# Four chained graph layers on one core: one head of the last layer turned by VectorE and placed through DRAM

## The chip, the cores and the metric

One core of a Trainium2 chip runs the whole program in one launch. The metric is the device time of that launch in microseconds (us); lower is better. The kernel before takes 1550.33 us in the median of three runs (1548.39 to 1551.59). Engines are named as in the profile: PE is TensorE (matmul), PEld its weight load, DVE VectorE, ACT ScalarE, POOL GpSimd, SP SyncE, which here issues nearly all DMAs.

## What is computed

Eight batches of 1024 nodes with 128 features pass through four layers, each followed by a residual addition and a row normalisation. Layer 0 is attention of `x W` with itself over a graph, layer 1 a chain of three graph convolutions, layer 2 a graph convolution with two dense layers and batch norms, layer 3 attention with four heads. Cut to what matters here:

```python
def _L2_gnn_ref(features, A, W1, b1, g1, be1, W2, b2, g2, be2):
    ...
    h = relu(batchnorm(x @ W1.T + b1, g1, be1))      # 256 wide
    out = h @ W2.T + b2
    out = batchnorm(out, g2, be2)

def _L3_gnn_ref(h, W, adj):
    B, N, IN_DIM, OUT_DIM, H = (2, 2048, 128, 128, 4)   # taken from h: here 8, 1024, 128, 128, 4
    qkv = (h @ W).reshape(Bn, Nn, 3, H, HEAD_DIM).transpose(2, 0, 3, 1, 4)
    q, k, v = (qkv[0], qkv[1], qkv[2])
    mask = where(adj == 0, -inf, 0.0)
    scores = einsum('bhid,bhjd->bhij', q, k) / sqrt(HEAD_DIM) + mask
    attn = softmax(scores, axis=-1)
    out = einsum('bhij,bhjd->bhid', attn, v)
x = layernorm(x + _L2_gnn_ref(x, adj, ...))
x = layernorm(x + _L3_gnn_ref(x, L3_gnn_W, adj))
```

## The kernel before, in words

**Layer 3** (`layer3`) handles one graph (batch) after another. A graph is 32 steps: four pairs of row blocks, in each pair four heads, for each head the two row blocks of 128 rows. A step turns one head's scores of 128 rows against 1024 columns into attention weights. There is no scheduler: each engine has its own program, and `walk` calls that engine's `step(at, st)` for every step, with `at(st + 2)` or `at(st - 8)` naming a step ahead or behind. The order on an engine is the order of the calls in its `step`; semaphores join the engines.

- PE: `turn` (L1438) transposes the 128x1024 exponentials `e_s` of step st in eight 128x128 blocks into PSUM `pE0`, `pE1`; `scores` (L1455) makes the scores of step st+3 into `pS`; `attend` (L1469) multiplies the turned weights `et` of the pair behind with V into `pV`, two of the eight column tiles at each of the steps 0, 2, 4, 6 (`ATTEND`); `prepare` (L1423 to L1430) makes x turned, K, Q and V of the graph after, at the steps in `PREP`.
- DVE: `row_min` (L1576) adds the mask to the scores of step st+2 and takes the row minimum, into one of four buffers of `e_s`; `evacuate` (L1585) copies `pE1` of step st to `et`; `finish` (L1591 to L1606) scales by the row sum and adds x, `statistics` is the row norm's; `prepare` (L1568) makes the low part of K and Q.
- ACT: `exponential` (L1524) of step st+1; `evacuate` (L1532) copies `pE0`, and in two of eight steps (`BOTH`) also `pE1` (L1536); `copy_sum`; `prepare` makes the high parts.
- SP: K and Q, each split into a high and a low part (`hi_s`, `lo_s`, heads stacked over the partitions), are laid out anew so that each head fills 128 partitions four times 32: `stack_k` at step 14 (L1324, 16 transfers of 128 KB), `stack_q` at steps 22 and 31 (L1328, 16 of 64 KB each), and `store` (L1361) writes finished rows at every eighth step.

All of SP's DMAs go through one queue, in the order of its program, and a wait of SP holds up everything behind it.

**Layer 2** (`layer2_graph`, `layer2_output`). The first part of `layer2_output` makes `out` graph by graph: ACT rectifies (L1173) the 256 hidden features into `r_f`, ACT (L1176) and DVE (L1215) round them to `r_hi`, DVE takes the rest `r_lo` (L1217), PE multiplies (L1152) three products `w_hi r_hi`, `w_hi r_lo`, `w_lo r_hi` for each of two halves and two feature blocks (12 in all), ACT adds the bias (L1185), DVE takes statistics (L1226).

## Time and profile before

| | |
|---|---|
| median of three runs | 1550.33 us (1548.39 to 1551.59) |
| the profiled execution | 1547.39 us |
| its span in the profile | 1545.6 us |
| granted PE clock, mean | 0.963 |
| PE busy | 1415.1 us (92%) |
| DVE busy | 1052.1 us (68%) |
| ACT busy | 926.6 us (60%) |
| DMA queue 1 (SP's) | 39456 packets, 46.89 MB, 12.4% of 16 engines |

The span runs from the program's first instruction to its last; the execution's own time is 1.8 us more. Busy shares are means over stages with different limits. Layer 2's output runs from 863 us, layer 3 from about 960 us to the end.

### The profile page before, as it was taken

What the parts mean: (1) busy time and instruction counts of PE and PEld (TensorE: products, weight loads), DVE (VectorE), ACT (ScalarE), POOL (GpSimd) and SP (SyncE); (2) the same over time, 40 slices, a digit from 0 to 9 for tenths busy, and PEclk for the clock granted to TensorE, in tenths of its full rate; (3) what the DMA queues carried; (4) which work ended last, traced back from release to release, by engine and by line L of the source; (5) the groups of instructions that cost most, each with busy time, mean ns of one, the idle gap of its engine ahead of it and who ended that gap; (6) DMA issues with size and microseconds to landing.
All of it is one profiled execution on the core that took longest, in us unless ns stands there. A gap on an engine that the chain in (4) does not pass through costs nothing. (4 is left out here: it accounts for less than half of the span.)

```text
span 1545.6 us, 28123 instructions
## 1 busy us (share of the span) xinstructions
PE 1415.1 (92%) x9396; PEld 1106.4 (72%) x9396; DVE 1052.1 (68%) x2145; ACT 926.6 (60%) x1682; POOL 267.7 (17%) x406
## 2 busy tenths in 40 slices
PE   5999999979999999999499653899999999999997
PEld 3788888858888888888388432666666666666665
DVE  5988888933341242331477774789888898889897
ACT  3666666642141142321423766789888998889896
POOL 1244434310010010100360013011111111111112
PEclk9999999999999999999799875899999999999999
DMA  7000000000000000000000000342332223231310
GB/s 221 1 1 1 0 0 0 0 25 1 1 0 0 0 0 0 0 0 0 13 1 1 0 0 19 91 92 61 81 71 64 63 66 73 53 84 41 89 39 15
DMA packets 39940, 48.98 MB, mean 32 GB/s; under 512 B 8480, under 2 KB 26272, under 8 KB 39840
## 3 DMA queue, kind: packets, MB, share of 16 engines
q1 hardware_dynamic: 39456, 46.89, 12.4%
q8 instruction: 59, 0.97, 0.3%
q10 hardware_dynamic: 384, 0.79, 0.2%
q14 instruction: 41, 0.34, 0.1%
HBM read 9.90 MB, written 4.19 MB: 9 GB/s over the span
## 5 line engine op out<-in xcount | busy, mean ns | idle before, releaser
L1576 DVE CUSTOM_DVE_ANT_0 l_e_s<-l_pS,keep_neg_a 128x1024 f32<-128x1024 f32 x256 | 311.8, 1218 | 30.2 <-PE l_pS L1455 24.5
L1524 ACT ACTIVATE l_e_s<-l_e_s,l_rmin 128x1024 f32<-128x1024 f32 x256 | 296.5, 1158 | 16.2 <-DVE l_rmin L1576 15.7
L1438 PEld LDWEIGHTS l_pE<-keep_ident,l_e_s 128*128 128x128 f32 x2048 | 221.3, 141 | 97.5 <-issue 83.0
L1438 PE MATMUL l_pE<-keep_ident,l_e_s 128*128 128x128 f32 x2048 | 279.5, 279 | 7.8 <-issue 2.3
L679 PE MATMUL l_ps<-graph_a2t,l_n_hi 128*128 128x512 f32 x512 | 201.0, 393 | 4.8 <-DVE l_n_lo L802 4.8
L679 PE MATMUL l_ps<-graph_a2t,l_n_lo 128*128 128x512 f32 x512 | 200.2, 391 | 0.0
L1455 PE MATMUL l_pS<-l_k,l_q 128*128 128x512 f32 x512 | 192.3, 457 | 8.0 <-DMA l_q<-l_lo_s 8.0
L1532 ACT COPY l_et<-l_pE 128x512 f32<-128x512 f32 x256 | 148.8, 581 | 32.5 <-PE l_pE L1438 30.3
L1585 DVE COPY l_et<-l_pE 128x512 f32<-128x512 f32 x192 | 132.0, 688 | 16.0 <-PE l_pE L1438 15.2
L1469 PE MATMUL l_pV<-l_et,l_v_n 128*32 128x256 f32 x2048 | 136.4, 385 | 0.0
L140 POOL TENSOR_TENSOR l_ln_ve<-l_ln_mv,l_ln_consts 128x2 f32<-128x2 f32 x64 | 12.8, 200 | 675.0 <-DVE l_ln_mv L127 675.0
L423 ACT ACTIVATE l_e_s<-l_e_s,l_rmin 128x1024 f32<-128x1024 f32 x64 | 73.8, 1152 | 86.8 <-DVE l_rmin L523 86.6
L372 PE MATMUL l_pV<-l_et,l_h_n 128*128 128x256 f32 x512 | 120.9, 379 | 1.7 <-DVE l_y L537 1.7
L679 PEld LDWEIGHTS l_ps<-graph_a2t,l_n_hi 128*128 128x128 f32 x512 | 96.7, 189 | 24.7 <-issue 5.0
L809 DVE TENSOR_TENSOR l_f_lo<-l_ps,l_f_hi 128x512 fp32r<-128x512 f32 x48 | 32.6, 691 | 116.0 <-ACT l_f_hi L761 116.0
L679 PEld LDWEIGHTS l_ps<-graph_a2t,l_n_lo 128*128 128x128 f32 x512 | 96.8, 189 | 19.8
L372 PEld LDWEIGHTS l_pV<-l_et,l_h_n 128*128 128x128 f32 x512 | 96.8, 190 | 17.0 <-issue 2.1
L1469 PEld LDWEIGHTS l_pV<-l_et,l_v_n 128*32 128x32 f32 x2048 | 53.7, 109 | 61.7 <-issue 38.0
L1455 PEld LDWEIGHTS l_pS<-l_k,l_q 128*128 128x128 f32 x512 | 80.6, 193 | 22.4 <-issue 18.9
L761 ACT ACTIVATE l_f_hi<-l_ps 128x512 fp32r<-128x512 f32 x48 | 27.9, 595 | 107.0 <-PE l_ps L679 106.8
L511 DVE TENSOR_TENSOR l_t_s<-l_pS,keep_neg_a 128x1024 f32<-128x1024 f32 x64 | 78.0, 1219 | 18.0 <-PE l_pS L359 17.8
L523 DVE CUSTOM_DVE_ANT_0 l_e_s<-l_e_s,l_t_s 128x1024 f32<-128x1024 f32 x64 | 78.9, 1233 | 0.2 <-DVE l_e_s L518 0.2
(225 smaller groups left out, 2581.4 us busy)
## 6 DMA issues: line engine op xcount, KB each, us to landing
l_q<-l_hi_s SPq DMA_DIRECT2D x128, 64.0 KB, 2.0
l_q<-l_lo_s SPq DMA_DIRECT2D x124, 64.0 KB, 2.0
l_k<-l_hi_s SPq DMA_DIRECT2D x56, 128.0 KB, 2.4
l_k<-l_lo_s SPq DMA_DIRECT2D x56, 128.0 KB, 2.4
keep_x_all<-in_x SPq DMA_DIRECT2D x8, 512.0 KB, 7.0
l_a_f<-in_adj SPq DMA_DIRECT2D x8, 512.0 KB, 10.4
out_x<-l_y SPq DMA_DIRECT2D x32, 128.0 KB, 1.8
l_k<-l_k SPq DMA_DIRECT2D x12, 128.0 KB, 2.8
```

Source lines behind the costliest of these rows:

```text
L372: last = nc.tensor.matmul(pV[:, 0, :], h_n[par][:, j, :], et[ib % 2][:, j, :], start=j == 0, stop=j == NT - 1)
L423: nc.scalar.activation(e_s[:, st % 4, :], e_s[:, st % 4, :], ACT.Exp, bias=rmin[:, st:st + 1], scale=-1.0, accum_out=rsum[:, st:st + 1]).t ...
L511: nc.vector.tensor_tensor(t_s[:, st % 4, :], pS[st % 2][:].rearrange("p a b -> p (a b)"), keep.neg_a[:, st, :], ALU.mult).then_inc(s["t_do ...
L523: nc.vector.tensor_tensor_reduce(out=e_s[:, st % 4, :], in0=e_s[:, st % 4, :], in1=t_s[:, st % 4, :], scale=1.0, scalar=3e38, op0=ALU.add, ...
L679: last = nc.tensor.matmul(bank(job)[:], v[:, at:at + P], keep.a2t[:, t, n * BANK:(n + 1) * BANK], start=t == 0 and k == 0, stop=t == NT - ...
L1438: last = nc.tensor.transpose(pE[k][:, j * P:(j + 1) * P], e_s[:, st % 4, (4 * k + j) * P:(4 * k + j + 1) * P], keep.ident[:])
L1455: last = nc.tensor.matmul(pS[st % 2][:, k, :], q4[:, h, at:at + P], k4[par][:, h, k * BANK:(k + 1) * BANK], start=True, stop=True)
L1469: last = nc.tensor.matmul(pV[h * HD:(h + 1) * HD, :], v_n[par][:, j, h * HD:(h + 1) * HD], et[ib % 2][:, h, j, :], start=j == 0, stop=j == ...
L1524: nc.scalar.activation(e_s[:, st % 4, :], e_s[:, st % 4, :], ACT.Exp, bias=rmin[:, st:st + 1], scale=-1.0, accum_out=rsum[:, st // 8, st % ...
L1532: nc.scalar.copy(et[ib % 2][:, h, 0:4, i2 * P:(i2 + 1) * P], pE[0][:].rearrange("p (j i) -> p j i", i=P))\
L1576: nc.vector.tensor_tensor_reduce(out=e_s[:, st % 4, :], in0=pS[st % 2][:].rearrange("p a b -> p (a b)"), in1=keep.neg_a[:, 2 * ib + i2, :] ...
L1585: nc.vector.tensor_copy(et[ib % 2][:, h, 4:8, i2 * P:(i2 + 1) * P], pE[1][:].rearrange("p (j i) -> p j i", i=P))\
```

## The change

- In each eight steps of layer 3 the two steps of head 0 (steps 0 and 1 of the pair, `BY_VECTOR`) are no longer turned by PE. DVE transposes their 128x1024 exponentials in 32x32 blocks into one buffer `e_t` (`turn`). SP (`move_turned`) writes `e_t` to DRAM (`e_turned`, 512 KB), once for each step; after the second it waits for that transfer and issues four loads of 32 partitions (256 KB each) that put the blocks in place (`et_blocks`). PE's `attend` waits for them (`et_in`). The next turning by DVE waits until the transfer out of `e_t` has landed (`e_t_out`).
- The copies of the other six steps are shared anew: ACT takes `pE0` of all and `pE1` of three, DVE `pE1` of three. `ATTEND` becomes four tiles at step 1, two at 4, two at 6.
- K and Q go through DRAM: two transfers of 512 KB (`stage`), a wait, then four loads for K (512 KB each) and four for each half of Q (256 KB each), in place of 16 + 32. SP's calls of `move_turned` come first in its `step`, so those of steps 16, 24 and 0 stand behind `stack_k`, `stage_q` with `stack_q(0)`, and `stack_q(1)`.
- `finish` scales both row blocks in one instruction.
- In layer 2's output the product with W2 is one plain f32 product in place of three with split operands; the rounding and the low parts go, the bias moves from ACT to DVE, and `l2_w2` is copied whole.

```diff
@@ layer2_output, PE @@
+                if not isinstance(b, int) or b >= 2:
+                    pe.wait_ge(s["o_done"], b - 1)
                 for n in range(HALVES):
                     for k in range(KH):
-                        pe.wait_ge(s["r_lo"], b * KH + k + 1)
-                        for i, (w, v) in enumerate(((l2.w2_hi, r_hi), (l2.w2_hi, r_lo), (l2.w2_lo, r_hi))):
-                            last = nc.tensor.matmul(ps[par][:, n, :], w[:, k * P:(k + 1) * P], v[:, par, k, n * BANK:(n + 1) * BANK],
-                                                    start=k == 0 and i == 0, stop=k == KH - 1 and i == 2)
+                        pe.wait_ge(s["r_done"], b * KH + k + 1)
+                        last = nc.tensor.matmul(ps[par][:, n, :], l2.w2[:, k * P:(k + 1) * P], r_f[:, par, k, n * BANK:(n + 1) * BANK],
+                                                start=k == 0, stop=k == KH - 1)
@@ layer2_output, DVE @@
+                b, par = at(0)
+                dve.wait_ge(s["o_ps"], b + 1)
+                dve.sem_inc(s["passed"], 1)
+                nc.vector.tensor_scalar(oT[:, bass.ds(b * N, N)], flat(ps[par]), l2.p2[:, 0:1], None, ALU.add).then_inc(s["o_done"], 1)
@@ layer3 @@
-    BOTH = range(1, STEPS, 4)
-    ATTEND = {0: [0, 1], 2: [2, 3], 4: [4, 5], 6: [6, 7]}
-    LOADS = 16 * 4 * NH
+    BY_VECTOR = (0, 1)
+    BOTH = (3, 5, 7)
+    TURNS = 8 - len(BY_VECTOR)
+    ATTEND = {1: range(0, 4), 4: range(4, 6), 6: range(6, 8)}
+    LOADS, FIRST_LOADS = 16 * 4, 16 * 4 * NH
@@ layer3, SP @@
+            def stage(dst, sem):
+                for k, src in enumerate((hi_s, lo_s)):
+                    sp.dma_start(dst[k], as_f32(src[:])).then_inc(s[sem], 16)
+
             def stack_k(b, par):
                 done(sp, "x_left", b * NP + ORDER.index((K, 1)) + 1)
+                stage(keep.k_stage, "k_out")
+                sp.wait_ge(s["k_out"], 32 * b)
                 for g in range(4):
-                    for h in range(NH):
-                        load_k(sp, par, g, h, (hi_s, lo_s)[g % 2], s["k_in"])
+                    sp.dma_start(as_f32(k4[par][g * HD:(g + 1) * HD, :, :]), keep.k_stage[g % 2].rearrange("(h r) n -> r h n", r=HD))\
+                        .then_inc(s["k_in"], 16)
...
+            def move_turned(b, par, st):
+                ib, i2 = st // 8, st % 8
+                use = b * GV + by_vector(st)
+                sp.wait_ge(s["e_t_done"], use + 1)
+                sp.dma_start(keep.e_turned[ib % 2, i2], e_t[:]).then_inc(s["e_t_out"], 16)
+                if i2 == 1:
+                    free(sp, "v_ps", b * PAIRS + ib)
+                    sp.wait_ge(s["e_t_out"], 16 * (use + 1))
+                    for q in range(4):
+                        blocks = keep.e_turned[ib % 2, :, :, q * NT * HD:(q + 1) * NT * HD]
+                        sp.dma_start(et_blocks[ib % 2][q * HD:(q + 1) * HD, :, :], blocks.rearrange("i (a r) n -> r (i a) n", r=HD))\
+                            .then_inc(s["et_in"], 16)
@@ layer3, PE @@
-                if now := at(st):
+                if st % 8 not in BY_VECTOR and (now := at(st)):
                     turn(*now)
@@ layer3, DVE @@
+            def turn(b, par, st):
+                use = b * GV + by_vector(st)
+                if not isinstance(use, int) or use > 0:
+                    dve.wait_ge(s["e_t_out"], 16 * use)
+                    dve.sem_inc(s["passed"], 1)
+                dve.wait_ge(s["e_done"], b * STEPS + st + 1)
+                nc.vector.transpose(e_t[:].rearrange("p (q t c) -> p t q c", q=4, c=HD),
+                                    e_s[:, st % 4, :].rearrange("p (t q c) -> p t q c", q=4, c=HD)).then_inc(s["e_t_done"], 1)
...
             def step(at, st):
                 if ahead := at(st + 2):
                     row_min(*ahead)
-                if st not in BOTH and (now := at(st)):
+                if st % 8 in BY_VECTOR and (now := at(st)):
+                    turn(*now)
+                elif st % 8 not in BOTH and (now := at(st)):
                     evacuate(*now)
```

DVE's order in the first graph at its steps 8 to 10, before (L1576 is the row minimum, its second row the reading of the accumulator; L1585 the copy to `et`):

```order
L1576 ISA l_e_s,l_rmin<-l_pS,keep_neg_a 128x1024 [waits l3_s_ps,l3_et_ps1]
L1576 ISA l_rmin 128x1
L1585 COPY l_et<-l_pE 128x4x128 [waits l3_et_ps1,l3_v_ps]
L1576 ISA l_e_s,l_rmin<-l_pS,keep_neg_a 128x1024 [waits l3_s_ps,l3_et_ps1]
L1576 ISA l_rmin 128x1
L1576 ISA l_e_s,l_rmin<-l_pS,keep_neg_a 128x1024 [waits l3_s_ps,l3_et_ps1]
L1576 ISA l_rmin 128x1
L1585 COPY l_et<-l_pE 128x4x128 [waits l3_et_ps1]
```

and after, at the same place (L1621 is the row minimum, L1633 the turning, L1641 the copy):

```order
L1621 ISA l_e_s,l_rmin<-l_pS,keep_neg_a 128x1024 [waits l3_s_ps,l3_et_ps1]
L1621 ISA l_rmin 128x1
L1633 STREAM_TRANSPOSE l_e_t<-l_e_s 128x8x4x32 [waits l3_e_t_out,l3_e_done]
L1621 ISA l_e_s,l_rmin<-l_pS,keep_neg_a 128x1024 [waits l3_s_ps,l3_et_ps1]
L1621 ISA l_rmin 128x1
L1633 STREAM_TRANSPOSE l_e_t<-l_e_s 128x8x4x32 [waits l3_e_t_out,l3_e_done]
L1621 ISA l_e_s,l_rmin<-l_pS,keep_neg_a 128x1024 [waits l3_s_ps,l3_e_t_done]
L1621 ISA l_rmin 128x1
L1641 COPY l_et<-l_pE 128x4x128 [waits l3_et_ps1,l3_v_ps]
```

The copy of step 8 has become a turning, and between two turnings, of which the second waits for the transfer of the first, stands one row minimum.

SP's order from K's layout for the second graph to Q's first half, before:

```order
L1324 DMA l_k_1<-l_hi_s 32x1024 [waits l3_x_left]
L1324 DMA l_k_1<-l_hi_s 32x1024 x3
L1324 DMA l_k_1<-l_lo_s 32x1024 x4
L1324 DMA l_k_1<-l_hi_s 32x1024 x4
L1324 DMA l_k_1<-l_lo_s 32x1024 x4
L1361 DMA out_x<-l_y 128x2x128 [waits l3_ln_normed]
L1328 DMA l_q<-l_hi_s 32x512 [waits l3_x_left,l3_s_ps]
L1328 DMA l_q<-l_hi_s 32x512 x7
L1328 DMA l_q<-l_lo_s 32x512 x8
```

and after (L1346 writes K or Q to DRAM, L1356 and L1370 load them, L1379 writes `e_t`, L1387 loads `et_blocks`):

```order
L1346 DMA k_stage<-l_hi_s 128x1024 [waits l3_x_left]
L1346 DMA k_stage<-l_lo_s 128x1024
L1356 DMA l_k_1<-k_stage 32x4x1024 [waits l3_k_out]
L1356 DMA l_k_1<-k_stage 32x4x1024 x3
L1379 DMA e_turned<-l_e_t 128x1024 [waits l3_e_t_done] x2
L1387 DMA l_et_blocks<-e_turned 32x8x256 [waits l3_v_ps,l3_e_t_out]
L1387 DMA l_et_blocks<-e_turned 32x8x256 x3
L1393 DMA out_x<-l_y 128x2x128 [waits l3_ln_normed]
L1346 DMA q_stage<-l_hi_s 128x1024 [waits l3_x_left]
L1346 DMA q_stage<-l_lo_s 128x1024
L1370 DMA l_q<-q_stage 32x4x512 [waits l3_q_out,l3_s_ps]
L1370 DMA l_q<-q_stage 32x4x512 x3
```

The transfers of `e_t` for steps 16 and 17 stand behind K's write, SP's wait for it and K's loads.

## Rows read from the trace of the kernel before

**Rows 1.** The page, busy time and share of the span of each engine.

```profile
PE 1415.1 (92%) x9396; PEld 1106.4 (72%) x9396; DVE 1052.1 (68%) x2145; ACT 926.6 (60%) x1682; POOL 267.7 (17%) x406
```

**Rows 2.** Timeline of SP's queue: start, length, what; first K loads of two graphs.

```profile
1003.70 1.87 SPq L1324 DMA_DIRECT2D l_k<-l_hi_s  x3
...
1432.90 1.17 SPq L1324 DMA_DIRECT2D l_k<-l_hi_s  x2
```

**Rows 3.** Busy us of PE, PEld, DVE, ACT, POOL; granted clock, DMA share, GB/s.

```profile
1003.70:1432.90 429.20, 421.79 (x3717) 290.11 (x3716) 377.42 (x772) 380.41 (x700) 55.86 (x102) 1.00 0.29 67
```

**Rows 4.** Waits in the same stretch: total us, times, longest us.

```profile
ACT l_et L1532 <- PE l_pE L1438: 22.5, 49, 1.8
DVE l_lo_s L1568 <- ACT l_hi_s L1520: 15.7, 19, 2.2
ACT l_hi_s L1520 <- DMA l_k<-l_lo_s: 8.2, 5, 2.3
```

**Rows 5.** Groups of DVE's instructions from 1010 to 1500 us: busy us, mean ns, idle before.

```profile
L1576 DVE CUSTOM_DVE_ANT_0 l_e_s<-l_pS,keep_neg_a 128x1024 f32<-128x1024 f32 x222 | 270.4, 1218 | 18.5 <-PE l_pS L1455 12.8 <-PE l_pE L1438 2.9 <-issue 2.8
L1585 DVE COPY l_et<-l_pE 128x512 f32<-128x512 f32 x166 | 114.1, 688 | 11.5 <-PE l_pE L1438 10.9
L1600 DVE TENSOR_TENSOR l_y<-l_p_prep,l_rinv 128x128 f32<-128x128 f32 x56 | 14.0, 287 | 4.7 <-DVE l_rinv L1593 3.2
```

**Rows 6.** Timeline, one turning by PE.

```profile
1209.31 1.09 PE L1438 MATMUL l_pE<-keep_ident,l_e_s 128*128 128x128 f32 x8
```

**Rows 7.** Timeline of DVE and SP's queue behind K's second half.

```profile
1217.66 1.21 DVE L1576 CUSTOM_DVE_ANT_0 l_e_s<-l_pS,keep_neg_a 128x1024 f32<-128x1024 f32 x1
1218.80 0.69 DVE L1585 COPY l_et<-l_pE 128x512 f32<-128x512 f32 x1
...
1218.93 0.37 SPq L1361 DMA_DIRECT2D out_x<-l_y  x1
1219.45 2.44 SPq L1324 DMA_DIRECT2D l_k<-l_hi_s  x4
```

**Rows 8.** Issue to landing: the page's DMA issues; then the x loads alone.

```profile
l_a_f<-in_adj SPq DMA_DIRECT2D x8, 512.0 KB, 10.4
out_x<-l_y SPq DMA_DIRECT2D x32, 128.0 KB, 1.8
...
DMA to landing us min/median/max: 4.2/7.0/13.5
```

**Rows 9.** Two DMA-bound stretches (adjacency, K loads), and issue durations (ns, min/median/max).

```profile
10.00:15.00 5.00, 3.84 (x9) 1.99 (x8) 0.00 (x0) 2.86 (x4) 1.69 (x1) 1.00 1.03 419
1220.00:1229.00 9.00, 8.91 (x80) 6.00 (x78) 8.62 (x19) 8.35 (x18) 0.00 (x0) 1.00 0.91 204
...
L314 SPq DMA_DIRECT2D l_a_f<-in_adj x8: 432/494/1478, 2.8 to 7.8; - x8
```

**Rows 10.** Layer 2's output: timeline rows and two stretches as in rows 3.

```profile
862.95 2.37 ACT L1173 ACTIVATE l2o_r_f<-l_hT,l2o_bn_shift,l2o_bn_scale 128x1024 f32<-128x1024 f32 x2 [5.11 <-DVE l2o_bn_shift L1093]
866.23 0.79 PE L1152 MATMUL l2o_ps<-l2o_r_hi,l_w_hi 128*128 128x512 f32 x1 [9.21 <-DVE l2o_r_lo L1217]
...
872.32 1.23 ACT L1173 ACTIVATE l2o_r_f<-l_hT,l2o_bn_shift,l2o_bn_scale 128x1024 f32 x1
...
891.88 1.23 ACT L1173 ACTIVATE l2o_r_f<-l_hT,l2o_bn_shift,l2o_bn_scale 128x1024 f32 x1
...
866.00:870.00 4.00, 3.77 (x8) 2.65 (x9) 3.46 (x5) 3.71 (x4) 0.00 (x0) 0.50 0.00 0
866.00:896.00 30.00, 23.77 (x75) 16.93 (x75) 25.46 (x30) 26.31 (x25) 0.00 (x0) 0.82 0.00 0
```

**Rows 11.** Timeline of PE and its weight loads: one plain f32 product.

```profile
1211.90 0.30 PEld L1430 LDWEIGHTS l_p_prep<-l_xT,keep_w_qkv 128*128 128x128 f32 x2
1212.01 1.02 PE L1430 MATMUL l_p_prep<-l_xT,keep_w_qkv 128*128 128x512 f32 x2
1212.44 0.19 PEld L1455 LDWEIGHTS l_pS<-l_k,l_q 128*128 128x128 f32 x1 [0.24 <-issue]
```

More of the change, by code:

```diff
@@ L1174, in rectify @@
                                          bias=t1["shift"][:, k:k + 1], scale=t1["scale"][:, k:k + 1]).then_inc(s["r_done"], 1)
[L1175 to L1176 removed]
             def first(at):
[L1179 to L1186 removed]
+                rectify(*at(0))
             def second(at):
@@ L1295, in layer3 @@
         rsum, rinv = m.sb("rsum", [P, PAIRS, 2, NH]), m.sb("rinv", [P, 2, 2, NH])
-        et = [m.sb(f"et{k}", [P, NH, NT, PW]) for k in range(2)]
+        et = [m.sb(f"et{k}", [P, NH - 1, NT, PW]) for k in range(2)]
+        et_blocks = [m.sb(f"et_blocks{k}", [P, 2 * 4, NT * HD]) for k in range(2)]
+        e_t = m.sb("e_t", [P, N])
         oT = m.sb("oT", [P, 2, PW])
@@ L1353, in stack_q, with stage_q @@
+            def stage_q(b, par):
+                done(sp, "x_left", b * NP + ORDER.index((Q, 1)) + 1)
+                sp.sem_inc(s["passed"], 1)
+                stage(keep.q_stage, "q_out")
+                sp.wait_ge(s["q_out"], 32 * b)
+                sp.sem_inc(s["passed"], 1)
             def stack_q(half):
+                part = slice(half * BANK, (half + 1) * BANK)
                 for g in range(4):
-                    for h in range(NH):
-                        load_q(sp, g, h, half, s[f"q_in{half}"])
+                    sp.dma_start(as_f32(q4[g * HD:(g + 1) * HD, :, part]), keep.q_stage[g // 2, :, part].rearrange("(h r) n -> r h n", r=HD))\
+                        .then_inc(s[f"q_in{half}"], 16)
@@ L1369, in step @@
                 if st == 22 and (later := at(st + STEPS)):
-                    done(sp, "x_left", later[0] * NP + ORDER.index((Q, 1)) + 1)
-                    sp.sem_inc(s["sp_passed"], 1)
+                    stage_q(later[0], later[1])
                     done(sp, "s_ps", (later[0] - 1) * STEPS + STEPS // 2)
+                    sp.sem_inc(s["passed"], 1)
                     stack_q(0)
@@ L1379, in _ @@
             load_first(sp, (2, 3), range(4))
-            stack_q(1)
+            for g in range(4):
+                for h in range(NH):
+                    load_q(sp, g, h, 1, s["q_in1"])
             walk(sp, STEPS, 0, 15, step)
@@ L1546, in step @@
                     exponential(*ahead)
-                if now := at(st):
+                if st % 8 not in BY_VECTOR and (now := at(st)):
                     evacuate(*now)
@@ L1615, in step @@
                     row_min(*ahead)
-                if st not in BOTH and (now := at(st)):
+                if st % 8 in BY_VECTOR and (now := at(st)):
+                    turn(*now)
+                elif st % 8 not in BOTH and (now := at(st)):
                     evacuate(*now)
```

131 lines of the change are left out of this document (66 added, 65 removed).

## The prediction

> **What bounds the kernel now.** The busy shares of the whole program [rows 1] say little, since stages with different limits are mixed. So I read the stretches. The K loads of the second graph and of the eighth (each graph's are issued while the graph before it runs) start at 1003.70 and 1432.90 us, six graphs apart [rows 2]: a graph of the last layer takes 71.53 us, 32 steps of 2.24 us, and eight steps (a pair of row blocks with four heads) take 17.88 us. In this stretch PE is busy 98%, ACT 89% and DVE 88% of the time [rows 3]. PE ends last: ACT's copies and DVE's wait for PE's turning, and DVE's row minima for PE's scores [rows 4, 5]. But the others are close behind: of eight steps DVE works 377.42/429.20 x 17.88 = 15.72 us and idles 2.16. The question is therefore what the change does to DVE once PE is relieved.
>
> **The last layer, eight steps without K and Q.** PE loses two of eight turnings (16 of 64 transposes; eight of them stand 1.09 us long in the timeline [rows 6]), about 2 us of 17.9, and ACT makes 9 copies in place of 10 (0.58 us less). Neither is charged: with them PE and ACT need less than 16 us and 15.5 us, so they cannot pace the loop if DVE needs more. DVE loses three copies of 0.688 us and merges two products of 0.287 into one [rows 5], of which one start at most can go; I take half of one: -2.06 - 0.15. It gains two turnings of 128x1024 into e_t. The trace has no such operation; the nearest rows are DVE's pass over 1024 elements, 1.22 us (its successor starts 1.14 us after it [rows 7]), and a copy of 512 elements at 0.69 as lower neighbour, which would be 1.2 to 1.4 for twice the width. I take 1.22, 2.44 for both, and leave twice that to a rival. Work: 15.72 + 2.44 - 2.21 = 15.95 us.
>
> The wait is what counts. There is one e_t. The turning of step 1 waits until the transfer of step 0's e_t to DRAM has landed, and between the two DVE has only the row minimum of step 3, 1.14 us. Behind the waiting turning stand DVE's row minima of the next steps, for which ACT's exponentials wait, so nothing passes it. How long such a transfer of 512 KB takes is not in the trace. Below: a 128 KB store lands in 1.8 us [rows 8], and 384 KB more at the 419 GB/s at which DRAM rows of 4 KB come in [rows 9] are 0.94 us, so 2.7. Above: the quickest 512 KB load of x landed in 4.2 us [rows 8], in pieces of 512 bytes and with company. The middle is 3.45; I take 3.6, the rest for SP, which must first see that the turning is done. The stall is 3.6 - 1.14 = 2.46 us. DVE's other idle times mostly end on PE and vanish; the one on ACT's high half of K and Q stays, 15.7 us in six graphs [rows 4] or 0.65 in eight steps. Eight steps then take 15.95 + 2.46 + 0.65 = 19.06 us, against 17.88: **+1.2 us, 32 times, +38 us**. With 2.7 us it is +0.3 (+9 us), with 4.2 us +1.8 (+57 us). The four loads back to et_blocks have some 16 us until PE attends, and cost nothing there: SP issues them in 2.0 us (0.5 each [rows 9]) and 1 MB lands in 4.0 us by the same rule. If that cover were gone, PE's attention would wait.
>
> **K and Q.** What goes: 16 + 32 short transfers per graph, of which K's 16 take SP 10 us (four take 2.44 [rows 7]), and ACT's wait for them, 8.2 us over five graphs [rows 4]; ACT has room, so I count nothing. What comes: SP's queue now carries e_t's transfers behind K's and Q's. Let T be DVE's start on the row minimum behind K's second half, at 1217.66 in the trace. There the store is issued at T+1.3 and K's first transfer at T+1.8 [rows 7]. The two 512 KB writes to DRAM land after 1.8 + 896 KB / 419 GB/s = 4.0 us, at T+5.8. SP waits for that and issues the 2 MB of loads at T+5.9; they land after 1.8 + 1920 KB / 419 GB/s = 6.5 us, at T+12.4. Step 16's turning is done at about T+6.3 (two steps of 2.0, a row minimum, a turning), but its transfer is issued after the loads and lands behind them, 1.25 us later, at T+13.65. The turning of step 17 could have started at T+7.4, so DVE stalls 6.2 us, 3.8 more than in a clean pair. Q in the same way: written by T+5.8, 1 MB of loads landed at T+9.9, e_t at T+11.15, a stall of 3.75, 1.3 more. Q's other half is issued a step and more ahead of step 0's turning and is through by then. Together 5.1 us per graph, **7 times, +36 us**. That loads already queued hold up a later transfer is how the adjacency's loads look: issued 0.5 us apart, they land after 10.4 us in the middle one [rows 8, 9]. With the rate at which the K loads run now, 204 GB/s [rows 9] (half the other, from SBUF to SBUF), for every transfer, the extras are 12.3 + 7.2 us, +137 us. I take 419, because it is measured between DRAM and SBUF in 4 KB pieces, as here.
>
> The Trainium skill ("DMA: Bandwidth & Descriptors", section "Bandwidth") has 1 MB from HBM at 6.15 us of transfer, where my row gives 2.5. By that figure each 1 MB step would last some 3.6 us longer, K and Q together about 18 us per graph, an estimate above the upper bound; the 419 GB/s of this trace is a measurement in this kernel, so it keeps the sum. The same page ("Rules for kernel authors") asks to issue a DMA early and wait late; this change waits one DVE instruction behind the issue, and by the rule the fixed cost shows in full. No row of this trace has such a wait on DVE.
>
> **Layer 2's output.** ACT's rectifications start at 872.32 and 891.88, four graphs apart: 4.89 us per graph, with ACT, DVE and PE all between 79 and 88% busy and a granted clock of 0.82 [rows 10]. After: ACT has 2.37 us, DVE gives up a rounding and two differences for one addition, and PE four products in plain f32, two records each; a pair of such records stands 1.02 us long at full clock, and the next weight load starts 0.54 to 1.0 us behind its own [rows 11]. So PE bounds it with 3.5 to 4.1 us, take 3.8: 8 x 1.1 = -9 us. Its first product starts 2.0 us sooner (no split; now 3.3 us after ACT's start at 862.95 [rows 10]). Against that, PE starts at the 1.2 GHz level, granted 0.50 until 870 [rows 10], where a product costs double, and it is the bound now: +9. **-2 us**, from -9 to +15. The weights' copy in two parts and the shorter split are under 1 us and cancel.
>
> **Sum.** 1545.6 + 38 + 36 - 2 = 1617.6 us of span. The profiled execution took 1547.39 us, 1.8 more than its span, and the median of the three runs is 2.9 above that: **1622 us**, 4.6% slower. A measurement of this kernel can tell 0.2% from no change, 3 us.
>
> **The rivals.** (A) The stall fills DVE's idle time and PE's relief comes through. DVE's period is its work plus (landing - 1.14); with 2.7 us and without the 0.65 it is 17.5 us, 0.36 less than now, 32 times: -12. If the writes pass the loads in the queue too, the sum is 1545.6 - 12 - 2, with 4.7 on top **1536 us**. The point is a landing under about 3.0 us and no queueing. For it: PE's 98% and DVE's idle 2.16 us; against it: both must hold, and 3.0 is near the lower bound. (B) Every transfer at 204 GB/s and landing 4.2: 1545.6 + 57 + 137 - 2 + 4.7 = **1742 us**. For it: K's present rows into the same 32 partitions; against it: the source is now DRAM, so SBUF is passed once. (C) A turning of 32x32 blocks of f32, written with a stride, takes twice a pass: 64 x 1.22 = +78, **1700 us**. The Trainium skill ("Vector Engine (DVE) Microarchitecture Reference") calls the block transpose pipelined to one element per cycle and lane, which would exclude it. No row here shows one. (D) The writes of e_t are not held up by the loads: 1545.6 + 38 - 2 + 4.7 = **1586 us**. That the change doesn't do what it says can be set aside: the order lists show both turnings and six transfers in each eight steps.
>
> **How the numbers follow.** Forecast 0.50 (its own range 1590 to 1665), A 0.12, B 0.10, C 0.12, D 0.16. The range 1570 to 1710 takes in the forecast, D and C and leaves out A and B. Faster: A, 0.12 less its part that comes out near zero, 0.11; same 0.02; slower 0.87.
>
> **What would show it.** In the profile after, DVE's turnings should wait for the DMA out of e_t, about 2.5 us on every odd one, some 6 us at step 17 and 4 at step 25, 64 turnings of about 1.2 us (two in each of 32 pairs), with e_t landing in about 3.6 us in clean pairs; PE busy should fall from 98% to below 80% (17.5 - 2 of 19.1 us and more); a graph should take about 81 us. I am wrong if DVE's idle time on DMA is under 1.5 us per eight steps, if the K loads don't precede e_t's landing, if PE's turnings still end the waits, or if layer 2's output stage moves by more than 15 us.

## The result, and the profile after

The changed kernel takes **1835.8 us** in the median (1828.7 to 1838.2, four runs) against 1550.6 for the kernel before on the same chip: 1.183 times as long (95% interval 1.180 to 1.187), 285 us more. The forecast was 1622 with a range to 1710: the direction was right, the size far too small.

From the page of the changed kernel: busy time of the engines, the waiting exponential, the turning by VectorE, and the DMA issues (KB each, median us to landing).

```profile
PE 1428.8 (78%) x8852; PEld 1099.1 (60%) x8852; DVE 1053.9 (58%) x2063; ACT 901.3 (49%) x1635; POOL 267.3 (15%) x406
...
L1566 ACT ACTIVATE l_e_s<-l_e_s,l_rmin 128x1024 f32<-128x1024 f32 x256 | 295.2, 1155 | 289.4 <-DVE l_rmin L1621 285.9
...
L1633 DVE STREAM_TRANSPOSE l_e_t<-l_e_s 128x1024 f32<-128x1024 f32 x64 | 79.5, 1243 | 197.1 <-DMA e_turned<-l_e_t 197.1
...
e_turned<-l_e_t SPq DMA_DIRECT2D x64, 512.0 KB, 2.6
l_et_blocks<-e_turned SPq DMA_DIRECT2D x128, 256.0 KB, 4.8
l_k<-k_stage SPq DMA_DIRECT2D x28, 512.0 KB, 7.6
```

Hardly any engine works longer than before in total (PE 1428.8 us for 1415.1, DVE 1053.9 for 1052.1, ACT and POOL less [rows 1]); the time went into waiting. The 64 turnings last 1.243 us each, and before them VectorE stood 197 us for the DMA out of `e_t`; ScalarE's exponentials stood 286 us behind VectorE. Four graphs between two writes of K, then a clean group of eight steps (one whose `e_t` has no layout of K or Q ahead of it in the queue; each graph has one), then a group behind K's loads (busy PE, PEld, DVE, ACT, POOL; granted clock, DMA share, GB/s):

```profile
1122.79:1557.26 434.47, 285.94 (x2208) 193.06 (x2206) 258.75 (x481) 248.15 (x449) 37.23 (x68) 0.83 0.52 141
```
```profile
1209.39:1232.61 23.22, 18.53 (x142) 12.21 (x142) 16.69 (x32) 16.30 (x31) 2.07 (x4) 0.93 0.42 127
1232.61:1262.00 29.39, 14.50 (x106) 10.01 (x107) 13.36 (x27) 12.06 (x23) 1.75 (x4) 0.77 0.62 156
```

A graph takes 434.47 / 4 = 108.6 us where it took 71.5 [rows 2, 3]. PE is busy 66% of the stretch, DVE 60%, ACT 57%: nothing is saturated. This clean group lasts 23.2 us, and not the 17.9 of before. From one first turning to the next, the eight clean groups of the trace last 20.2 to 23.8 us, 22.4 in the mean.

The clean group's two turnings on VectorE (start, us, what, idle time before it), and SP's queue under them:

```profile
1209.39 1.24 DVE L1633 STREAM_TRANSPOSE l_e_t<-l_e_s 128x1024 f32<-128x1024 f32 x1
1210.55 1.18 DVE L1621 CUSTOM_DVE_ANT_0 l_e_s<-l_pS,keep_neg_a 128x1024 f32<-128x1024 f32 x1
1211.67 0.08 DVE L1621 DVE_READ_ACCUMULATOR2_ANT l_rmin<- 128x1 f32 x1
1214.60 1.25 DVE L1633 STREAM_TRANSPOSE l_e_t<-l_e_s 128x1024 f32<-128x1024 f32 x1 [2.85 <-DMA e_turned<-l_e_t]
...
1222.08 1.23 DVE L1621 CUSTOM_DVE_ANT_0 l_e_s<-l_pS,keep_neg_a 128x1024 f32<-128x1024 f32 x1 [1.84 <-PE l_pS L1492]
```
```profile
1210.73 5.55 SPq L1379 DMA_DIRECT2D e_turned<-l_e_t  x2
```

The stall is 2.85 us, where 2.46 was forecast: this transfer landed 3.6 us after its issue, and from the start of the row minimum to the second turning pass 4.05 us. That is one of two kinds. In five of the eight clean groups the transfer landed in 2.6 us and the stall was 1.8 (below, 1321.86), in three it was 2.8 to 3.0; the mean is 2.2. The same place behind K's loads:

```profile
1232.61 1.24 DVE L1633 STREAM_TRANSPOSE l_e_t<-l_e_s 128x1024 f32<-128x1024 f32 x1
...
1247.64 1.25 DVE L1633 STREAM_TRANSPOSE l_e_t<-l_e_s 128x1024 f32<-128x1024 f32 x1 [12.66 <-DMA e_turned<-l_e_t]
```

The second turning of the very first group, then of a group behind Q's first half, behind its second, and of a clean group:

```profile
985.13 1.25 DVE L1633 STREAM_TRANSPOSE l_e_t<-l_e_s 128x1024 f32<-128x1024 f32 x1 [14.33 <-DMA e_turned<-l_e_t]
...
1169.81 1.25 DVE L1633 STREAM_TRANSPOSE l_e_t<-l_e_s 128x1024 f32<-128x1024 f32 x1 [5.87 <-DMA e_turned<-l_e_t]
...
1192.84 1.25 DVE L1633 STREAM_TRANSPOSE l_e_t<-l_e_s 128x1024 f32<-128x1024 f32 x1 [4.50 <-DMA e_turned<-l_e_t]
...
1321.86 1.25 DVE L1633 STREAM_TRANSPOSE l_e_t<-l_e_s 128x1024 f32<-128x1024 f32 x1 [1.80 <-DMA e_turned<-l_e_t]
```

SP's queue from K's write at 1230.10 on, and two stretches of the wait (columns as above):

```profile
1230.10 0.34 SPq L1346 DMA_DIRECT2D k_stage<-l_hi_s  x1
1230.48 0.43 SPq L1346 DMA_DIRECT2D k_stage<-l_lo_s  x1
1234.12 2.45 SPq L1356 DMA_DIRECT2D l_k<-k_stage  x4
1236.68 12.64 SPq L1379 DMA_DIRECT2D e_turned<-l_e_t  x2
...
1271.44 8.22 SPq L1379 DMA_DIRECT2D e_turned<-l_e_t  x2
...
1296.79 7.42 SPq L1379 DMA_DIRECT2D e_turned<-l_e_t  x2
...
1319.03 4.50 SPq L1379 DMA_DIRECT2D e_turned<-l_e_t  x2
```
```profile
1236.00:1246.00 10.00, 1.44 (x10) 0.82 (x8) 0.00 (x0) 0.73 (x3) 0.00 (x0) 0.80 1.03 229
1242.00:1248.00 6.00, 0.00 (x0) 0.00 (x0) 0.36 (x1) 0.00 (x0) 0.00 (x0) 0.51 0.73 180
```

K's write took until SP could issue the loads 4.0 us later, as forecast. But with all 16 DMA engines full (DMA share 1.03) the loads move 229 GB/s, and `e_t`, behind them, holds VectorE for 12.66 us. PE stands for 14.68 us here, and from 1242 us on its granted clock is 0.51, the 1.2 GHz level. From the second K layout on, VectorE waits 12.7 to 13.0 us behind K's loads; it waits 5.9 to 8.4 behind Q's first half, 4.2 to 5.2 behind its second (in five of seven; in the other two the wait isn't put down to a transfer), and 1.8 to 3.0 in clean groups. The very first `e_t` stands behind the first graph's own K and Q loads: 14.33 us, which the forecast didn't have.

Layer 2's output, answering [rows 10] (ScalarE's rectifications; then PE's stretch from 866 us):

```profile
872.27 2.37 ACT L1174 ACTIVATE l2o_r_f<-l_hT,l2o_bn_shift,l2o_bn_scale 128x1024 f32 x2 [2.06 <-PE l2o_ps L1153]
875.70 2.37 ACT L1174 ACTIVATE l2o_r_f<-l_hT,l2o_bn_shift,l2o_bn_scale 128x1024 f32 x2 [1.06 <-PE l2o_ps L1153]
```
```profile
866.00:870.00 4.00, 3.13 (x4) 1.45 (x5) 0.00 (x0) 4.00 (x4) 0.00 (x0) 0.50 0.00 0
```

A graph takes 3.43 us, PE ends the waits, and it starts at granted 0.50. From the first rectification to the second phase it is 35.6 us (865.58 to 901.19), 9.4 less than before; what lies ahead of it is 2.6 later. Net -6.8 us. In e1 below, with the same layer 2, the stage begins 1.5 us later than before, so about a microsecond of the 2.6 is scatter.

### The profile page after: what moved, and what is told of

It reads as the page before. It is cut to its first block and busy times, and to the rows that moved or that the text cites. A ratio compares the mean times of both kernels' runs of the same rounds, so it can differ in the third digit from the quotient of the medians.

```text
span 1826.5 us, 27553 instructions
## 1 busy us (share of the span) xinstructions
PE 1428.8 (78%) x8852; PEld 1099.1 (60%) x8852; DVE 1053.9 (58%) x2063; ACT 901.3 (49%) x1635; POOL 267.3 (15%) x406
## 5 line engine op out<-in xcount | busy, mean ns | idle before, releaser
L1475 PE MATMUL l_pE<-keep_ident,l_e_s 128*128 128x128 f32 x1536 | 247.2, 308 | 231.6 <-DVE l_et L1641 230.2
L1475 PEld LDWEIGHTS l_pE<-keep_ident,l_e_s 128*128 128x128 f32 x1536 | 197.4, 159 | 306.0 <-DVE l_et L1641 236.9
L1621 DVE CUSTOM_DVE_ANT_0 l_e_s<-l_pS,keep_neg_a 128x1024 f32<-128x1024 f32 x256 | 311.2, 1216 | 105.2 <-PE l_pS L1492 100.6
L1492 PE MATMUL l_pS<-l_k,l_q 128*128 128x512 f32 x512 | 211.7, 506 | 39.9 <-DVE l_rmin L1621 17.1
L1633 DVE STREAM_TRANSPOSE l_e_t<-l_e_s 128x1024 f32<-128x1024 f32 x64 | 79.5, 1243 | 197.1 <-DMA e_turned<-l_e_t 197.1
L1492 PEld LDWEIGHTS l_pS<-l_k,l_q 128*128 128x128 f32 x512 | 94.3, 220 | 69.6 <-issue 34.5
L1508 PE MATMUL l_pV<-l_et,l_v_n 128*32 128x256 f32 x1536 | 131.7, 389 | 0.0
L1508 PE MATMUL l_pV<-l_et_blocks,l_v_n 128*32 128x256 f32 x512 | 130.6, 389 | 0.0
L1574 ACT COPY l_et<-l_pE 128x512 f32<-128x512 f32 x192 | 111.0, 578 | 31.9 <-PE l_pE L1475 30.9
L1508 PEld LDWEIGHTS l_pV<-l_et_blocks,l_v_n 128*32 128x32 f32 x512 | 49.4, 111 | 66.8 <-issue 40.0
```

The source lines that it names most:

```text
L1475: last = nc.tensor.transpose(pE[k][:, j * P:(j + 1) * P], e_s[:, st % 4, (4 * k + j) * P:(4 * k + j + 1) * P], keep.ident[:])
L1492: last = nc.tensor.matmul(pS[st % 2][:, k, :], q4[:, h, at:at + P], k4[par][:, h, k * BANK:(k + 1) * BANK], start=True, stop=True)
L1508: last = nc.tensor.matmul(pV[h * HD:(h + 1) * HD, :], v_n[par][:, j, h * HD:(h + 1) * HD], e_j, start=j == 0, stop=j == NT - 1)
L1574: nc.scalar.copy(et[ib % 2][:, h - 1, 0:4, i2 * P:(i2 + 1) * P], pE[0][:].rearrange("p (j i) -> p j i", i=P))\
L1621: nc.vector.tensor_tensor_reduce(out=e_s[:, st % 4, :], in0=pS[st % 2][:].rearrange("p a b -> p (a b)"), in1=keep.neg_a[:, 2 * ib + i2, :] ...
L1633: nc.vector.transpose(e_t[:].rearrange("p (q t c) -> p t q c", q=4, c=HD), e_s[:, st % 4, :].rearrange("p (t q c) -> p t q c", q=4, c=HD)) ...
```

## The experiments

All were timed beside the kernel before, whose medians were 1548 to 1550 us. "Loop" is the time of two graphs, taken between K writes (K loads in e1) two apart; for the changed kernel it is 218.4 us (1230.10 to 1448.46). It is one pair of graphs: the neighbouring pairs give 214.1 to 220.4 in the changed kernel, and 180.2 to 187.3 in e11.

### e1 and e2: without the turned head

```diff
-    BY_VECTOR = (0, 1)
-    BOTH = (3, 5, 7)
-    ATTEND = {1: range(0, 4), 4: range(4, 6), 6: range(6, 8)}
+    BY_VECTOR = ()
+    BOTH = (1, 5)
+    ATTEND = {0: [0, 1], 2: [2, 3], 4: [4, 5], 6: [6, 7]}
```

e1 also loads K and Q as the kernel before; layer 2 and `finish` stay changed. e2 keeps K and Q through DRAM.

> PE turns all heads as before, K and Q go in short transfers from SBUF to SBUF as before; what is left of the change is layer 2's plain f32 product and the merged scaling. Both theories: layer 2's output stage was 9.4 us shorter in the changed kernel's trace and some 2.6 us went ahead of it, so 1540 to 1546 us. If it is above 1570, part of the loss sits outside layer 3's turning and transfers.

> PE turns all heads, K and Q through DRAM. Theory (the K and Q loads cost only by holding up e_t's transfers in the queue): nobody waits behind them here, so within 5 us of e1. Rival (the way through DRAM is itself too late for PE's scores or ACT's reuse of the high and low parts): over 20 us above e1, with PE waiting for k_in or q_in.

Measured: e1 1537.0 us, 0.992 (0.990 to 0.994), loop 143.9; e2 1538.1 us, 0.993 (0.991 to 0.994), loop 144.5. Both lie below the 1540 to 1546 expected for e1; e2 is within 5 us of e1, as its theory said. Layer 2 and `finish` gain 13 us in the medians, where the forecast had 2 and 32 x 0.15. The two profiles show 7.7 us, and all of it ahead of layer 3, whose first exponential starts 8.5 us earlier (962.97 against 971.49); e1's loop of 143.9 is that of the kernel before, 143.6, so the merged `finish` gains nothing that can be seen. K and Q through DRAM cost nothing while no transfer of `e_t` stands behind them. The whole loss of 299 us against e1 belongs to the turned head and what it meets in the queue.

### e3: the turned head, K and Q as before

```diff
-                stage(keep.k_stage, "k_out")
-                sp.wait_ge(s["k_out"], 32 * b)
+                for g in range(4):
+                    for h in range(NH):
+                        load_k(sp, par, g, h, (hi_s, lo_s)[g % 2], s["k_in"])
```

(Q in the same way.)

> DVE turns head 0 through DRAM, K and Q go directly in 16 and 32 short transfers. Theory (whatever stands in SP's queue ahead of e_t's transfer adds its full length to DVE's stall): K's 16 take SP 10 us and Q's 16 take 10 us each, so no better than the changed kernel, 1800 to 1870 us. Rival (it is the way of K and Q through DRAM that costs): under 1700 us.

Measured: 1833.5 us, 1.182 (1.180 to 1.184), as the changed kernel. The way through DRAM is not the cause: with 16 + 32 transfers from SBUF to SBUF VectorE waits for `e_t` as long in all (200.8 us against 197.1), 8.1 to 10.0 us behind K and up to 9.1 behind Q's second half.

### e4: K's and Q's loads issued behind the turned head's transfers

```diff
+                if st == 18 and (later := at(st + STEPS)):
+                    place_k(later[0], later[1])
+                if st == 26 and (later := at(st + STEPS)):
...
                     stack_q(0)
-                if st == STEPS - 1 and (later := at(st + STEPS)):
-                    done(sp, "s_ps", later[0] * STEPS)
+                if st == 2 and (now := at(st)) and not (isinstance(now[0], int) and now[0] == 0):
+                    done(sp, "s_ps", now[0] * STEPS)
```

`place_k` holds K's wait and four loads, which stood at step 14 behind K's write; Q's halves stood at 22 and 31.

> The changed kernel with the loads of K issued at step 18 instead of 14, of Q's halves at 26 and at step 2 of the next graph instead of 22 and 31, so that each stands behind both transfers of e_t; writes to DRAM stay. Theory (queueing): the stalls of steps 17, 25 and 1 (12.7, 8 and 4 to 5 us) fall to that of a clean pair, 2.9 us; DVE's waits for e_t go from 197 to about 95 us in all and the time falls by 100 to 140 us, to about 1700 to 1735. Rival (the loss is mainly the starved engines and PE's clock in every pair, queue or not): the time falls by less than 60 us.

Measured: 1768.5 us, 1.142 (1.140 to 1.143), 67 us less, between the two theories. Waits from 1000 to 1700 us:

```profile
DVE l_e_s L1626 <- PE l_pS L1497: 127.0, 90, 7.6
...
DVE l_e_t L1638 <- DMA e_turned<-l_e_t: 72.4, 27, 4.2
...
PE l_pS L1497 <- DMA l_q<-q_stage: 39.3, 7, 6.5
```

The longest wait for `e_t` in this stretch falls from 13.0 to 4.2 us, and all of them together from 197 to 90, as expected; the time doesn't follow. Part of what that gave returns as PE waiting for Q, which now comes late once in each graph, with VectorE behind it.

### e5: turned by VectorE, but not moved

The six transfers of the turned head are left out: `e_t` is overwritten, and head 0 attends to constants.

```diff
-                if st % 8 in BY_VECTOR and (now := at(st)):
-                    move_turned(*now)
-                    dve.wait_ge(s["e_t_out"], 16 * use)
+                    dve.wait_ge(s["e_t_done"], use)
```

> The changed kernel without e_t's transfers to DRAM and back: DVE turns head 0 but nothing moves it, PE attends to constant blocks for head 0 (that part of the output is left out). Theory (all of the loss is the wait for e_t's landing and what starves behind it; the turning itself costs 1.24 us and PE's relief is real): about 16.6 us for eight steps, 1490 to 1515 us, below both kernels. Rival (the uneven steps, with PE and ACT idle in steps 0 and 1 and full in 2 to 7, lose the relief by themselves): 1540 us or more.

Measured: 1589.9 us, 1.026 (1.024 to 1.028), loop 161.4. Even with free transfers the change would be slower than the kernel before, and 53 us slower than e1: the rival was right. From 1000 to 1500 us no engine is full:

```profile
1000.00:1500.00 500.00, 425.57 (x3510) 275.81 (x3510) 406.92 (x762) 386.57 (x709) 57.94 (x106) 0.96 0.36 92
```

### e6 and e7: the wait moved away by five buffers

Head 0's turned weights go to two of five buffers of `e_s`, so the second turning waits for no transfer; the row minimum of step 5, and that of the next step 0, do. e7 adds e4's order, with Q's first half at step 22.

```diff
-        e_s = m.sb("e_s", [P, 4, N])
+        e_s = m.sb("e_s", [P, 5, N])
+    SLOT, TURNED = (0, 1, 2, 3, 1, 4, 2, 3), (4, 0)
-                    dve.wait_ge(s["e_t_out"], 16 * use)
...
+                elif at == 5 or at == 0 and not first:
+                    dve.wait_ge(s[f"e_t_out{0 if at == 5 else 1}"], 16 * (b * PAIRS + st // 8 + (at == 5)))
```

The last two lines stand in `row_min`.

> Same transfers and same order on SP; e_s and e_t are one ring of five buffers, so that step 1 is turned into step 0's place at once, and the landing is waited for by the row minimum of step 5 instead, two steps later. Theory: the stall of clean pairs (2.9 us and its consequences) goes, the K and Q stalls shrink by some 4 us each; 1836 falls to 1600 to 1680. Rival (it is the queue alone, and the clean wait was nearly free): above 1740 us.

> Five buffers as in e6, K's loads at step 18 and Q's second half at step 2, behind e_t's transfers, Q's first half at 22 as in the changed kernel (e4 showed that 26 makes PE wait 5 to 7 us per graph). Theory: both waits are gone but for a few us per graph, PE's relief remains: 1500 to 1550 us, perhaps below e1's 1537. Rival (moving 2 MB per eight steps at 200 to 250 GB/s fills the queue so far that blocks or K come late whatever the order): above 1600 us, with PE waiting for et_in or k_in.

Measured: e6 1674.9 us, 1.081 (1.077 to 1.084), loop 179.8; e7 1665.4 us, 1.074 (1.072 to 1.076). The buffer is worth 161 us; the order of the loads, which gave 67 us with one buffer, gives 10 here. e6 is where its theory had it (1600 to 1680). My theory for e7 (1500 to 1550) missed widely; its rival had the time (above 1600) but not the wait, since TensorE doesn't wait for K or `et_blocks`: VectorE's row minima still wait for `e_t`, 43 us in six times against e6's 66 in fifteen. e16 below shows where that comes from. e6 from 1000 to 1600 us:

```profile
DVE l_e_s L1626 <- DMA e_turned<-l_e_s: 66.4, 15, 9.2
```

### e8: PE kept busy

24 transposes of constants behind the first four tiles of `attend`, to hold the clock up.

```diff
+                if 0 in tiles:
+                    for k in range(24):
+                        nc.tensor.transpose(pE[0][:, k % 4 * P:(k % 4 + 1) * P], keep.ident[:], keep.ident[:])
```

> The changed kernel with 24 transposes of the identity (some 2.6 us at full clock, result unused) on PE behind the first four tiles of each attention, where PE then stands idle in DVE's stall. Theory (PE's clock falls in the stalls and the slow steps after them are a large part of what the stall costs beyond itself): granted clock of the stage from 0.84 to over 0.9, time lower by 10 to 40 us. Rival (the clock is a bystander, since PE's steps after the stall wait for ACT and DVE anyway): same within 5 us, or slower by up to 2.6 x 31 = 80 us where the transposes do not fit the idle time.

Measured: 1823.2 us, 1.176 (1.174 to 1.178), 13 us less. From 1000 to 1700 us, e8 and then the changed kernel (columns as above):

```profile
1000.00:1700.00 700.00, 524.84 (x4189) 374.50 (x4188) 416.73 (x769) 403.10 (x728) 58.11 (x106) 0.88 0.53 143
```
```profile
1000.00:1700.00 700.00, 462.34 (x3568) 312.38 (x3568) 417.07 (x770) 400.73 (x725) 57.92 (x106) 0.83 0.53 142
```

The clock rose from 0.83 to 0.88, not to the 0.9 and more of the theory, whose time (10 to 40 us less) held. The slow clock is probably part of the loss, by some 13 us at least, as the added transposes can only cost time; its whole share stays open.

### e9 and e10: ScalarE copies earlier

```diff
-    BOTH = (3, 5, 7)
+    BOTH = (2, 3, 5)
```

e9 on e5, e10 on e7.

> The kernel of e5 (which leaves out the transfers of the turned head: it is turned, and head 0 attends to constants), with the steps at which ScalarE also takes VectorE's half of the copy changed from 3, 5, 7 to 2, 3, 5. In e5 VectorE's copy of step 2 stood behind two turnings and the finish, and TensorE's turning of step 3 waited for it. Theory (that late copy is most of the 53 us by which e5 is longer than e1): 1545 to 1570 us, TensorE's waits for VectorE's copy fall from 44 us to under 15. Rival (the two steps in a row without TensorE turning and the finish behind them leave the engines uneven whoever copies): 1580 to 1605 us, and the wait only moves to other rows.

> The kernel of e7 (five buffers, K's loads behind, whole computation) with ScalarE's extra copies at steps 2, 3, 5. Theory as in e9: falls from 1665 to about 1625 to 1645 us. Rival: within 1% of e7, 1655 to 1680 us, since there the waits for transfers decide the pace and not the copy.

Measured: e9 1592.1 us, 1.027 (1.025 to 1.029), the rival; e10 1660.4 us, 1.072 (1.070 to 1.073), the rival as well. In e9 TensorE's waits for VectorE's copy did go, but waits for the row minimum came in their place. A wait named in a list is not yet a cause.

### e11 and e12: K's and Q's bytes taken away

From graph 2 on, K's and Q's transfers carry 64 columns, with all waits in place; scores there are made from mostly old K and Q.

```diff
+            def cols(b, part):
+                return part if isinstance(b, int) and b == 1 else slice(part.start, part.start + 64)
```

e11 on the changed kernel, e12 on e6.

> The changed kernel, with K's and Q's way through DRAM cut to 64 of their columns from graph 2 on (number and order of the transfers and all waits stay; scores there are made from mostly old K and Q). It takes away the bytes that the transfers of the turned head stand behind. The clean group of eight steps took 23.2 us, four of them 92.8 a graph against 108.45 measured. Theory (what queues behind K's and Q's bytes is that difference, 15.7 us a graph, 6 graphs): 1720 to 1750 us. Rival (the turned head's own 1 MB each eight steps and the slower clock make it): over 1790 us.

> The kernel of e6 (five buffers) with K's and Q's transfers cut to 64 columns from graph 2 on, as in e11. e6 took 1675 us, e5 without transfers of the turned head 1590. Theory (with the wait for the buffer put off, only queueing behind K's and Q's bytes is left of the cost of the transfers): 1590 to 1620 us. Rival (the turned head's own transfers still end waits): over 1640 us.

Measured: e11 1725.1 us, 1.114 (1.113 to 1.116), loop 187.3; e12 1611.4 us, 1.040 (1.038 to 1.042), loop 160.0. Both theories hold. K's and Q's bytes cost 111 us in the changed kernel: (218.4 - 187.3) / 2 = 15.5 a graph by these loops, 111 / 6 = 18.4 by the whole time. Between e11 and e12 lie 114 us, which the single buffer costs without those bytes. In the loop e12 equals e5 (160.0 and 161.4), so with a buffer to spare and a free queue the 1 MB out and 1 MB back per group cost nothing. The 21 us of e12 over e5 lie ahead of that loop. Some 13 are in the very first group, 28.1 us from first turning to first turning (966.63 to 994.75) against 15.3 in e5 (967.25 to 982.50): SP issues the first graph's own loads until 980.8 and only then `e_t`. The other 8 come between the first and the second write of K (86.2 us against 78.3), where graph 1's K and Q are whole.

### e13 and e14: what the turning itself costs

e13 is e5 without the transpose (head 0 is turned by nobody). e14 is e9 with the second turning at the next step.

```diff
-                if st % 8 in BY_VECTOR and (now := at(st)):
-                    turn(*now)
+                if st % 8 == 0 and (now := at(st)):
+                    turn(*now)
+                if st % 8 == 2 and (now := at(st - 1)):
+                    turn(*now)
```

> The kernel of e5 without VectorE's turnings as well: head 0's weights are turned by nobody, and head 0 attends to constants. Against e1 an eight-step group then has 16 of TensorE's turnings, two of VectorE's copies and two of ScalarE's less. Theory (VectorE's two turnings in a row are what e5 loses): the time falls below e1, to 1400 to 1490 us. Rival (the engines wait for one another because TensorE's work is missing in two steps in a row, whatever VectorE does in them): over 1540 us.

> The kernel of e9 (no transfer of the turned head; ScalarE's extra copies at steps 2, 3, 5), with the second turning moved on VectorE from step 1 to step 2, behind the finish of the pair ahead. Theory (the burst of two turnings and the finish with no room between them is the loss): 1560 to 1580 us against e9's 1592. Rival (the work of these steps is only shifted by one and the same row minimum waits for it): 1585 to 1600 us.

Measured: e13 1522.6 us, 0.983 (0.981 to 0.984), loop 142.1; e14 1557.6 us, 1.005 (1.004 to 1.007), loop 150.6. e13 fell between its theories. (Against e1 a group has three of VectorE's copies and one of ScalarE's less, not two and two.) Taking out 64 turnings saves 67 us, 1.05 us of each 1.24, so they lie almost wholly on the path. But even with nobody turning head 0 the kernel is only 14 us shorter than e1, though 64 turnings of 1.09 us, some 70 us, are gone from TensorE. e14 is 2 us below its theory's 1560 to 1580: two steps apart, the turnings cost 34 us less. The same place in e9 and in e14, VectorE:

```profile
1221.31 1.24 DVE L1615 STREAM_TRANSPOSE l_e_t<-l_e_s 128x1024 f32<-128x1024 f32 x1
...
1223.59 1.24 DVE L1615 STREAM_TRANSPOSE l_e_t<-l_e_s 128x1024 f32<-128x1024 f32 x1
1224.75 0.16 DVE L1629 RECIPROCAL l_rinv<-l_rsum 128x8 f32<-128x8 f32 x1
...
1226.32 1.22 DVE L1604 CUSTOM_DVE_ANT_0 l_e_s<-l_pS,keep_neg_a 128x1024 f32<-128x1024 f32 x1
```
```profile
1224.16 0.20 DVE L1629 RECIPROCAL l_rinv<-l_rsum 128x8 f32<-128x8 f32 x1
...
1225.78 1.23 DVE L1604 CUSTOM_DVE_ANT_0 l_e_s<-l_pS,keep_neg_a 128x1024 f32<-128x1024 f32 x1
1226.93 0.08 DVE L1604 DVE_READ_ACCUMULATOR2_ANT l_rmin<- 128x1 f32 x1
1226.93 1.24 DVE L1615 STREAM_TRANSPOSE l_e_t<-l_e_s 128x1024 f32<-128x1024 f32 x1
```

In e9 the second turning and the finish stand between two row minima, 3.85 us from one start to the next (1222.47 to 1226.32), and ScalarE and TensorE wait for row minima. In e14 the finish stands between one pair of row minima and the turning between the next, 2.73 and 2.58 us (1223.05, 1225.78, 1228.36).

### e15 and e16: both remedies in the whole computation

e15 is the changed kernel with e14's order and `BOTH` of e9; e16 adds e7's order of the loads.

> The changed kernel, whole, with one edit for the order: the second turning on VectorE at step 2 instead of 1, ScalarE's extra copies at steps 2, 3, 5. Theory: the burst goes (34 us, e14), and of the wait for the one buffer what a clean group shows (2.85 us of DMA wait, 32 times, less the step of 2.1 us that now lies between, some 65 us): 1720 to 1750 us. Rival (a later turning only starts the transfers into the 32-partition blocks later, and TensorE then waits for them): over 1790 us.

> e15 with K's loads issued at step 18, Q's first half at 22 and its second at step 2, each behind the turned head's transfers. e4 and e7 moved them so: 67 us with the one buffer, 10 with five. Theory (queueing behind the loads is independent of the order of the steps): 1650 to 1690 us. Rival (the queue is full either way, as in e7): within 20 us of e15.

Measured: e15 1693.8 us, 1.093 (1.091 to 1.095), loop 184.2; e16 1686.6 us, 1.089 (1.087 to 1.091). e15 fell by 142 us, more than the 100 expected: a step between the turnings hides the transfer of a clean group. Of the eight clean groups only the first still waits (0.66 us); they last 18.1 to 18.3 us, the last one 16.5. Behind K's loads VectorE still waits 9.8 to 11.0 us in each graph. Of 16 turnings from 1220 to 1400 us five waited:

```profile
  DMA e_turned<-l_e_t: 28.6, 5
```

e16 gained 7 us, which its rival had (within 20 us of e15); but 1686.6 lies in its theory's range (1650 to 1690) too, so the time alone doesn't decide. The trace does. SP's queue in e16:

```profile
1202.27 2.12 SPq L1358 DMA_DIRECT2D l_k<-k_stage  x4
...
1207.43 0.42 SPq L1346 DMA_DIRECT2D q_stage<-l_lo_s  x1
1220.70 1.74 SPq L1370 DMA_DIRECT2D l_q<-q_stage  x4
1222.88 8.87 SPq L1379 DMA_DIRECT2D e_turned<-l_e_t  x2
```

The wait behind K's loads is gone (at most 0.35 us), but K's loads now stand ahead of Q's write, SP waits for that write until 1220.70, and `e_t` of step 24 comes behind: VectorE waits 12.6 to 14.7 us there, against 1.9 to 4.2 in e15. So Q's first half was not behind the turned head's transfers, in e16 or in e7, and the two don't show what a queue free of this would give. The queueing was moved, not removed. The best kernel of all that compute everything is e1, 0.992 of the kernel before: layer 2's product and the merged scaling, without the turned head.

## Why the prediction was wrong

The forecast had 38 + 36 - 2 = +72 us; measured were 285. Term by term:

- **The clean group: +1.2 us forecast, +4.5 measured** (22.4 in the mean of eight against 17.9; 23.2 in the one shown), some 143 us instead of 38 over 32 groups. The wait I had put at 2.46 us was 1.8 or 2.8 to 3.0, 2.2 in the mean, and the turning at 1.22 was 1.24; those held, the wait in part by luck, as the value forecast lies between two that occur. What failed is the step around them, "DVE's other idle times mostly end on PE and vanish", with only 0.65 us kept, and that PE and ACT "cannot pace the loop". VectorE's work in the clean group shown was 16.69 us (15.95 forecast) and its idle time beside the wait 23.22 - 16.69 - 2.85 = 3.7 us, of which 1.84 in one piece, ended by PE's scores. e5 shows it without any wait for a transfer: 161.4 / 8 = 20.2 us a group, where work and idle time were to make 16.6. I had added up the busy times of one engine over eight steps, as if the steps could borrow from one another. They didn't: e14 gives back 34 us by moving one turning by one step, and e13 says that TensorE's relief alone was worth 14. That the two `pS` and four `e_s` buffers set the limit on borrowing is argued; no run without the transfers has more of them. Some 9 of e5's 53 us are something else, the halts at the loop's jump described at the end.
- **K and Q: 5.1 us a graph forecast, 15.5 to 18.4 measured** (e11). The order, the write's 4 us and the queueing were as told; the rate of the loads was mis-sized. I took 419 GB/s from the adjacency's loads [rows 9]; the stretch with K's loads shows 229 with its DMA engines full. That makes K's stall 12.66 us in place of 6.2. Behind Q's first half VectorE stood 5.9 to 8.4 us in place of 3.75, and behind its second 4.2 to 5.2, where a clean group's 2.46 was forecast. Over the clean 2.2 these are some 10, 5 and 2.5 us, together about what e11 measured. The row of 204 GB/s for K's loads was before me, and I set it aside as being from SBUF to SBUF; e3 loses as much in all with that source. The Trainium skill ("DMA: Bandwidth & Descriptors", section "Bandwidth") has the 6.15 us for 1 MB by which I estimated some 18 us a graph more than the 5.1. That total of 23 came nearer than 5.1, but by luck: the page's row is for 128 partitions, where the trace shows 419 GB/s, and K's write of 1 MB took the 4.0 us that my row gave.
- **The first group: nothing forecast, a stall of 14.33 us measured**, against 1.8 to 3.0 in a clean group. The prediction has no term for the first graph's own loads of K and Q, which stand ahead of the first `e_t`. e12 against e5 puts it at 13 us, with five buffers.
- **Layer 2's output: -2 forecast, -6.8 measured.** PE bounds it, with 3.43 us a graph, below the 3.5 to 4.1 taken; the slow start cost less than the 9 us set against it. The merged `finish`, put at 0.15 us a group, shows no gain (e1).

Of the rivals, A asked for a landing under 3.0 us and no queueing; with SP's part the landing was 3.0 us in five clean groups and 4.05 in the one shown, the queueing was there, and TensorE's relief did not come through even without transfers (e5). B was nearest at 1742, still 94 us short, and right in half of its mechanism: the loads into 32 partitions ran at about 204 GB/s (229), the writes at the 419 that I had taken, and it too had nothing for the uneven steps. C was wrong: the block transpose takes 1.243 us, which agrees with one element per cycle and lane, as the Trainium skill has it ("Vector Engine (DVE) Microarchitecture Reference", section "The reshape front-end and per-opcode configuration"): the row minimum over as many elements takes 1.216. D was wrong, e11 shows the queueing.

What the loss of 299 us against e1 consists of, by the runs: 53 the turnings and the uneven steps without any transfer (e5), 114 the single buffer (e11 against e12), 111 K's and Q's bytes ahead of `e_t` in the queue (e11), and 21 that e12 has over e5, 13 of them in the first group. Each of the four is the step from one run to the next, so they add up by construction, and they overlap: with five buffers K's and Q's bytes cost 64 us (e6 against e12), and with the turnings apart one buffer suffices for clean groups. The slower clock is inside all of them.
